# Gated cross attention and top-2 experts: normalising the probabilities while they are turned, and gathering the expert rows by a table

## The chip, the cores and the metric

The kernel runs on one core of a Trainium2 chip. The metric is the device time of one execution in microseconds (us). TensorE is called PE here, VectorE DVE, ScalarE ACT, GpSimd POOL, and SyncE SP, which only issues DMAs. The engines run side by side and meet through semaphores; each executes its own instructions in order.

## What is computed

The reference, cut to what matters (x is 8 x 112 x 256, ctx is 8 x 375 x 256, all fp32):

```python
n   = layernorm(x)                                   # the latents; normed again in the attention
q   = (norm(n) @ Wq) * 64**-0.5                      # 8 heads of 64
k   = concat(rope(norm(ctx) @ Wk), norm(n) @ Wk)     # 375 + 112 = 487 keys
v   = concat(norm(ctx) @ Wv, norm(n) @ Wv)
x1  = x + tanh(g_xattn) * (softmax(q @ k.T) @ v) @ Wo
x2  = layernorm(x1)
P   = softmax(x2 @ Wg); top 2 of 8 experts, shares P_i / (P_1 + P_2 + 1e-9)
y_e = gelu(x2 @ W1[e] + b1[e]) @ W2[e] + b2[e]       # 256 -> 1024 -> 256
out = x1 + tanh(g_ffn) * (share_1 * y_e1 + share_2 * y_e2)
```

## The kernel before

**Attention.** `frame` (L402) runs eight batches of 112 rows; each engine has its own `head` function that is called for the eight heads of a batch, and the last batch is written out by hand in `last_batch` of each engine. The work of neighbouring batches overlaps: tables such as `VALUES_AT` (L377) say at which head the late work of the batch before is done, and `prepare` lays the next batch's projections between the heads.

For one head, PE makes the scores (`scores`, L1258, two heads side by side), DVE their row maximum (`row_max`, L955), ACT the exponentials with their row sum in `total` (`exponent`, L719), and DVE 1/total (`invert`, L960). PE turns the probabilities in four pieces of 125 columns by the transposition with the identity (`transpose_probs`, L1266), ACT copies the turned ones out (`keep_prob`, L727), and PE multiplies them with the values (`values`, L1283: for a pair of heads four pieces by two heads, each head in 64 columns of its own). What comes out is heads turned, 64 channels by 112 rows, not yet divided by the total. So `values` also makes two matmuls (L1290) that spread 1/total over the same shape beside it in `po`; ACT copies the heads out of PSUM (`high_out`, L735) and DVE multiplies the copy by the spread (`scale_heads`, L964). `project_output` (L1426) multiplies the heads by Wo; DVE adds the residual (L978; L1041 for the last batch).

**Routing.** Batches are routed in three groups: six, then the seventh, then the eighth (`GROUPS`, L49). For a group PE turns the rows (`turn`, L1336), makes the logits (`logits`, L1343) and counts the rows of each expert (`place`, L1365 and L1367); DVE finds the top two (`find`), marks them, weighs them (`weigh`, L151 to L159) and computes each row's slot in the list of its expert (`place`, L165 to L168). Each expert has a region of 1024 rows in `rows_scratch`. POOL then sends every row there twice, once for each chosen expert, by an indirect DMA of 112 rows (`scatter`, L179), with the row's share and its number in two extra columns. The region was filled with blank rows before (`blank`, two DMAs of 4257 KB).

**Experts.** `experts` works on 14 tiles of 256 rows: the first of each expert and six more, which a plan of DVE (`make_plan`, L1683 to L1700) gives to the experts that have more rows. SP loads the rows of a tile (`load_rows`, L1546) and the weights three experts ahead (`load_weights`, L1553 and L1556); for an extra tile it first reads the plan (`value_load`). PE turns the rows (`turn_rows`, L1779), multiplies by W1 (`up`, L1794 to L1796: three products of high and low parts) and by W2 (`down`, L1832 to L1834). ACT splits rows and weights into high parts (`high_rows` L1644, `high_up` L1630, `high_down`) and computes the gelu (L1621); DVE makes the low parts (`low_rows` L1704, `split_hidden`, `low_up`, `low_down`). The product times the row's share goes to `yv` (`out_rows`, half on DVE, L1733, half on ACT), and POOL adds it to the output by an indirect DMA (`add`, L1601). Before the first tile the biases b2 are added to the residual rows by four products (L1769, `add_bias` L1513), and the low parts of the first expert's W2 are made (`low_down_first`, L1519).

Of the kernel before, what the change touches and what calls it, by code (L numbers as in the profile page):

```python
# [44 lines left out]
XROWS = E * REGION + T  # L45
ROW = D + 2
# [39 lines left out]
class Router:  # L86
# [6 lines left out]
    def __init__(self, keep, sem):  # L93
# [8 lines left out]
        self.slots = keep("slots", [M, 2, B], I32)  # L102
        self.step = Steps(sem("router_step"))
        self.top_done, self.found, self.left_done, self.rexp_done, self.hits_done, self.gated = (
            sem(n) for n in ("top_done", "found", "left_done", "rexp_done", "hits_done", "gated"))
        self.base_done, self.pnorm_done = sem("base_done"), sem("pnorm_done")
        self.slot_done, self.slots_done, self.scattered, self.tables_set = (
            sem(n) for n in ("slot_done", "slots_done", "scattered", "tables_set"))
# [36 lines left out]
    def weigh(self, dve, rows1, rows2, gates, n):  # L145

        c = GROUPS[n]
        count = c.stop - c.start
        red = self.red
        dve.wait_ge(self.rexp_done, n + 1)  # L150
# [5 lines left out]
        self.step(dve, dve.tensor_tensor(self.share[:, :, c], self.left[:, c, 0:2].rearrange("q b k -> q k b"),  # L156
                                         red[:, 2:3, c].broadcast_to([M, 2, count]), ALU.mult))
        dve.tensor_scalar(rows1[:, c, D], self.share[:, 0, c], gates[0:M, 1:2], None, ALU.mult).then_inc(self.gated, 1)
        dve.tensor_scalar(rows2[:, c, D], self.share[:, 1, c], gates[0:M, 1:2], None, ALU.mult).then_inc(self.gated, 1)  # L159
# [10 lines left out]
    def spread(self, dve):  # L170

        dve.wait_ge(self.slots_done, len(GROUPS))
        shares = self.share[:].rearrange("q k (b a) -> q k b a", a=1).broadcast_to([M, 2, B, E])
        self.step(dve, dve.tensor_tensor(self.both[:], self.sel[:], shares, ALU.mult))
        dve.tensor_tensor(self.pnorm[:], self.both[:, 0], self.both[:, 1], ALU.add).then_inc(self.pnorm_done, 1)

    def scatter(self, pool, rows_dram, rows1, rows2, b):
        for c, rows in enumerate((rows1, rows2)):
            pool.indirect_dma_start(out=rows_dram, out_offset=bass.IndirectOffsetOnAxis(  # L179
                ap=self.slots[:, c, b:b + 1], axis=0), in_=rows[:, b, :], in_offset=None) \  # L180
                .then_inc(self.scattered, 16)


def build_program(nc, x, ctx, g_xattn, g_ffn, gamma_x, beta_x, gamma_l, beta_l, wq, wkv, wo,
                  wg, w1, b1, w2, b2, rope, out):
    rows_dram = nc.dram_tensor("rows_scratch", [XROWS, ROW], F32).ap()
    with ExitStack() as whole:
# [13 lines left out]
        rows1 = keep("rows1", [M, B, ROW])  # L201
        x2 = rows1[:, :, 0:D]
        rows2 = keep("rows2", [M, B, ROW])
        blank = keep("blank", [P, 2, ROW])

# [4 lines left out]
        def sem(name):  # L210
# [8 lines left out]
                  rows_dram, blank, rows1, rows2, router, beside, **weights)  # L219
        of_experts = experts(nc, sem, over_at, beside, w1, b1, w2, b2, out, rows_dram, x_all, rows1, rows2, router, ident, gates, w1s, w2s, w1n, w2n, wide, deep,  # L220
# [30 lines left out]
def attention(nc, sem, x, ctx, g_xattn, g_ffn, gamma_x, beta_x, gamma_l, beta_l, wq, wkv, wo, rope,  # L251
              wg, w1, w2, x_all, x2, tokh, tokl, wg_t, wg_c, ident, gates, neg_half, ws, wn, w1s, w2s, w1n, w2n, wide, deep,
              rows_dram, blank, rows1, rows2, router, beside, w1_loaded, w2_loaded, w1h_done, w1l_done, w2h_done, w2l_done, filled):


    with ExitStack() as st:
# [16 lines left out]
        krot = sb("krot", [JR, 2, INNER])  # L273
        krow = sb("krow", [JR, JT, INNER])
        ctx_t = sb("ctx_t", [JR, 2, JT, D])
        kcos, ksin = krot[:, 0], krot[:, 1]
# [18 lines left out]
        cf = sb("cf", [P, JT, KD, JR])  # L295
# [7 lines left out]
        out_t, heads = sb("out_t", [P, HP, M]), sb("heads", [P, HP, M])  # L303
        lf = [w[:].rearrange("p a m -> p (a m)") for w in (out_t, heads)]
# [11 lines left out]
        centred, last_copied = sem("centred"), sem("last_copied")  # L316
        affine_tr, affine_done = sem("affine_tr"), sem("affine_done")
        turned, tokf_done, logit_done = sem("turned"), sem("tokf_done"), sem("logit_done")
        row_copied, x1_kept = Tally(sem("row_copied"), 1), Tally(sem("x1_kept"), 1)
# [20 lines left out]
        inv_done = tally("inv_done", H)  # L340
        ptr_done, probt_done = tally("ptr_done", H), tally("probt_done", H)
        av_done, out_done, heads_done = tally("av_done", HP), tally("out_done", HP), tally("heads_done", HP)
# [25 lines left out]
        column_sums = pv[:, B * E:(B + 1) * E]  # L368

# [4 lines left out]
        TABLES = E + 6  # L374
# [68 lines left out]
        def sync(sp):  # L443
# [23 lines left out]
            sp.wait_ge(blank_set, 3)  # L467
            for n in range(2):
                sp.dma_start(rows_dram.rearrange("(a s p) c -> s p a c", s=2, p=P)[n],
                             blank[:, n:n + 1, :].broadcast_to([P, XROWS // T, ROW])).then_inc(filled, 16)  # L470
# [6 lines left out]

        def gpsimd(pool):
            for c in (crstd_done, cl_done, rope_done, krow_done, orstd_done, row_copied, x1_kept):
                c.start(pool)  # L480
# [14 lines left out]
            def set_tables():  # L495
# [9 lines left out]
                for rows in (rows1, rows2):  # L505
                    pool.iota(rows[:, :, D + 1].bitcast(I32), pattern=[[M, B]], base=0, channel_multiplier=1) \
                        .then_inc(set_, 1)

            def latents(s):
# [4 lines left out]
                if s == 11:  # L514
                    pool.memset(blank[:], 0.0).then_inc(blank_set, 1)
                    pool.wait_ge(blank_set, 1)
                    for n in range(2):
                        pool.iota(blank[:, n, D + 1:D + 2].bitcast(I32), pattern=[[0, 1]], base=TOK + n * P,
                                  channel_multiplier=1).then_inc(blank_set, 1)
# [916 lines left out]
def experts(nc, sem, over_at, beside, w1, b1, w2, b2, out, rows_dram, x_all, rows1, rows2, router, ident, gates, w1s, w2s, w1n, w2n, wide, deep,  # L1436
            w1_loaded, w2_loaded, w1h_done, w1l_done, w2h_done, w2l_done, filled):

    with ExitStack() as st:
# [148 lines left out]
        def gpsimd(pool):  # L1588
# [16 lines left out]
            for i in range(TILES):  # L1605
                add(i)
# [280 lines left out]
```

## Time and profile before

| | |
|---|---|
| median of 3 runs | 477.19 us (474.48 to 477.88) |
| the profiled execution | 477.8 us |
| its span, first to last instruction | 475.5 us |
| busy: PE, DVE, ACT, POOL | 429.6, 293.2, 267.3, 206.1 us |
| mean granted PE clock | 0.959 |
| moved by DMA | 55.10 MB |

In a timeline a row is an instruction or a run of equal ones: start in the span, duration, engine, line, operation, the tile written and those read, the number of records, and in brackets the idle time before it and who ended it. PE's matmuls are pipelined, so the distance of two starts tells what one costs. A granted clock of 1.00 is PE at 2.4 GHz, 0.50 is 1.2 GHz.

### The profile page before, as it was taken

What the parts mean: (1) busy time and instruction counts of PE and PEld (TensorE: products, weight loads), DVE (VectorE), ACT (ScalarE), POOL (GpSimd) and SP (SyncE); (2) the same over time, 40 slices, a digit from 0 to 9 for tenths busy, and PEclk for the clock granted to TensorE, in tenths of its full rate; (3) what the DMA queues carried; (4) which work ended last, traced back from release to release, by engine and by line L of the source; (5) the groups of instructions that cost most, each with busy time, mean ns of one, the idle gap of its engine ahead of it and who ended that gap; (6) DMA issues with size and microseconds to landing.
All of it is one profiled execution on the core that took longest, in us unless ns stands there. A gap on an engine that the chain in (4) does not pass through costs nothing.

```text
span 475.5 us, 9180 instructions
## 1 busy us (share of the span) xinstructions
PE 429.6 (90%) x3169; PEld 363.0 (76%) x3169; DVE 293.2 (62%) x717; ACT 267.3 (56%) x569; POOL 206.1 (43%) x209
## 2 busy tenths in 40 slices
PE   1799978999999999999989538999999999999993
PEld 1788755777777777777767423989999999999993
DVE  4654843465463737363447246698888888788861
ACT  2541164848575766757565212556666666666640
POOL 3342035555666566575540741014444444234443
PEclk9999998999999999999999865799999999999997
DMA  7300010000000089920820244946876767784223
GB/s 233 103 2 32 1 33 0 27 10 8 26 2 32 0 254 227 235 52 1 291 73 2 78 161 149 304 141 187 243 222 196 231 182 205 224 249 106 46 27 39
DMA packets 41830, 55.10 MB, mean 116 GB/s; under 512 B 1729, under 2 KB 37137, under 8 KB 41792
## 3 DMA queue, kind: packets, MB, share of 16 engines
q1 hardware_dynamic: 36816, 48.88, 33.7%
q0 software_dynamic: 4960, 5.72, 7.4%
q8 instruction: 22, 0.36, 0.3%
q14 instruction: 16, 0.13, 0.1%
q10 hardware_dynamic: 16, 0.00, 0.0%
HBM read 39.45 MB, written 15.16 MB: 115 GB/s over the span
## 4 chain that ended last, share of the span: by engine, by line
PE 63%; POOL 12%; DVE 9%; issue 7%; DMA 3%; ACT 3%; another core or an unknown queue 1%; POOLq 1%; ACTq 0%; SPq 0%; DVEq 0%
PE ph L1794 5%; PE ph L1795 5%; PE ph L1796 5%; PE sc L1258 5%; PE py L1832 4%; PE py L1833 4%; PE py L1834 4%; PE po L1283 4%; PE pt L1266 4%; POOL krot L434 3%; POOL krow L440 3%; POOL krot L430 3%; PE pk L1112 3%; PE pk L1113 2%; PE pk L1114 2%
## 5 line engine op out<-in xcount | busy, mean ns | idle before, releaser
L1601 POOL DMA_INDIRECT out<-yv,xt x28 | 62.1, 2217 | 120.5 <-DVE yv L1733 116.3
L1621 ACT ACTIVATE hf<-ph,b1t 128x256 f32<-128x256 f32 x112 | 47.1, 472 | 51.8 <-PE ph L1796 51.1
L955 DVE TENSOR_REDUCE negmax<-sc 112x1 f32<-112x487 f32 x64 | 39.6, 660 | 59.0 <-PE sc L1258 58.9
L727 ACT COPY probt<-pt 125x448 f32<-125x448 f32 x64 | 34.2, 537 | 44.3 <-PE pt L1266 44.3
L719 ACT ACTIVATE prob<-sc,negmax 112x487 f32<-112x487 f32 x64 | 42.2, 664 | 22.4 <-DVE negmax L955 22.3
L1283 PEld LDWEIGHTS po<-probt,vals 125*64 125x64 f32 (+1 forms) x512 | 25.5, 139 | 22.1 <-issue 18.9
L1715 DVE TENSOR_TENSOR hl<-hf,hh 128x512 fp32r<-128x512 f32 x56 | 38.8, 693 | 1.9
L1713 DVE CAST hh<-hf 128x512 fp32r<-128x512 f32 x56 | 24.2, 432 | 23.8 <-ACT hf L1621 23.0
L1266 PEld LDWEIGHTS pt<-ident,prob 112*125 112x125 f32 x256 | 35.0, 188 | 5.0 <-issue 2.2
L1266 PE MATMUL pt<-ident,prob 112*125 112x112 f32 x256 | 37.8, 271 | 0.0
L1258 PE MATMUL sc<-keys,queries 64*112 64x488 f32 x128 | 35.1, 626 | 1.3 <-ACT keys L687 1.0
L430 POOL TENSOR_TENSOR krot<-krow,rope_t 125x512 f32<-125x512 f32 x21 | 26.7, 1271 | 18.9 <-ACT krow L675 18.7
L1794 PE MATMUL ph<-th,wide_h 128*128 128x256 f32 x112 | 32.9, 294 | 1.5 <-DVE tl L1704 1.5
L1283 PE MATMUL po<-probt,vals 125*64 125x112 f32 (+1 forms) x512 | 32.4, 270 | 1.1 <-issue 0.9
L1795 PE MATMUL ph<-tl,wide_h 128*128 128x256 f32 x112 | 32.8, 293 | 0.0
L538 POOL TENSOR_TENSOR cl<-cf,ch 128x500 fp32r<-128x500 f32 (+1 forms) x16 | 15.8, 990 | 39.1 <-ACT ch L669 39.1
L1796 PE MATMUL ph<-th,wide_l 128*128 128x256 f32 x112 | 32.6, 291 | 0.0
L1832 PE MATMUL py<-deep_h,hh 128*128 128x256 f32 x112 | 32.0, 286 | 0.0
L1833 PE MATMUL py<-deep_l,hh 128*128 128x256 f32 x112 | 31.4, 280 | 0.0
L1834 PE MATMUL py<-deep_h,hl 128*128 128x256 f32 x112 | 31.4, 280 | 0.0
L1795 PE MATMUL ph<-tl,w1h_odd 128*128 128x256 f32 x112 | 31.4, 280 | 0.0
L1794 PE MATMUL ph<-th,w1h_odd 128*128 128x256 f32 x112 | 31.4, 280 | 0.0
(305 smaller groups left out, 1284.0 us busy)
## 6 DMA issues: line engine op xcount, KB each, us to landing
w_first<-in_L_ffn_W SPq DMA_DIRECT2D x10, 1024.0 KB
w_next<-in_L_ffn_W SPq DMA_DIRECT2D x10, 1024.0 KB, 8.2
rows_scratch<-blank SPq DMA_DIRECT2D x2, 4257.0 KB, 32.6
w_third<-in_L_ffn_W SPq DMA_DIRECT2D x8, 1024.0 KB
xt<-rows_scratch SPq DMA_DIRECT2D x14, 258.0 KB, 2.7
ctx_t<-in_ctx SPq DMA_DIRECT2D x8, 375.0 KB
w_first<-in_L_xattn_Wkv SPq DMA_DIRECT2D x1, 1024.0 KB, 8.3
x_all<-in_x SPq DMA_DIRECT2D x2, 448.0 KB, 4.3
```

The source lines that it names most:

```text
L719: act.activation(prob[:, prob_at(h), 0:JA], sc[h % 2][0:M, 0:JA], ACT.Exp, bias=negmax[:, h % 2:h % 2 + 1], accum_out=total[:, p, h:h + 1] ...
L1258: pe.matmul(sc[u][0:M, 0:JP], queries[r, p, a], keys[r, p, a], start=True, stop=True, tile_position=(u * DH, 0)).then_inc(score_done.sem, 1)
L1266: last = pe.transpose(pt[h % 2][0:JR, j * M:(j + 1) * M], prob[:, prob_at(h), j * JR:(j + 1) * JR], ident[0:M, 0:M])
L1283: pe.matmul(po[r, 0:M], vals[0:rows, p, j, a * P + u * DH:a * P + (u + 1) * DH], probt[0:rows, a % 2, j, u], start=j == 0, stop=j == NT - ...
L1601: pool.indirect_dma_start(out=out, out_offset=bass.IndirectOffsetOnAxis(ap=xt[i % 3][:, n, D + 1:D + 2].bitcast(I32), axis=0), in_=yv[:, i ...
L1621: last = act.activation(hf[:, n % 3, u], ph[n % 3][:, u * T:(u + 1) * T], ACT.Gelu, bias=b1t[:, col])
L1794: pe.matmul(dst, w1h[p][:, k, c], th[:, p, k], start=k == 0, stop=False)
L1795: pe.matmul(dst, w1h[p][:, k, c], tl[:, p, k], start=False, stop=False)
L1796: last = pe.matmul(dst, w1l[p][:, k, c], th[:, p, k], start=False, stop=k == KD - 1)
L1832: pe.matmul(dst, hh[:, n % 3, u, c], w2h[p][:, f], start=f == 0, stop=False)
L1833: pe.matmul(dst, hh[:, n % 3, u, c], w2l[p][:, f], start=False, stop=False)
L1834: last = pe.matmul(dst, hl[:, n % 3, u, c], w2h[p][:, f], start=False, stop=f == FB - 1)
```

## The change

It does three things.

The probabilities are turned by a plain matmul instead of a transposition, and the identity on its moving side is replaced by `scaled`, the identity with 1/total on its diagonal, which DVE makes for each head (`scale_ident`). PE waits for it where it waited for the exponentials. The two spreading matmuls, the copy `out_t` and DVE's multiplication of the heads are gone; ACT copies from PSUM to `heads`.

The rows aren't scattered. SP stores each normed row once (`store_rows`) with its eight shares, one column for each expert (`store_weights`). A table `where` of 128 x 66 row numbers, one column for each block of 128 rows, is computed: DVE and POOL make for each group a 0/1 matrix of lanes and a matrix of lines that holds row numbers (`split`, `blocks`, `lanes`, `lines`), PE sums their products (`list_rows`, 16 matmuls), and DVE turns the sum into row numbers, with blank ones where it is zero (`finish`). POOL gathers a tile's 256 rows by two indirect DMAs (`gather`): those of three tiles before the first addition, then those of one more tile after each tile's additions. The additions to the output use the same table. For the extra tiles the table goes through a DRAM copy, from which SP loads six pieces after the plan.

Around the first tile: the transposed shares are four pieces of 16 rows, tanh(g_ffn) is in the shares already, two of the four bias products stay before the rows of the first tile, one follows their turning and one the first group of products; two bias additions and both halves of `low_down_first` stand inside DVE's work on tile 0. In `out_rows` the share's column depends on the expert, so for extra tiles DVE reads the plan.

The core of the diff:

```diff
 def transpose_probs(t, p, h):
-    pe.wait_ge(exp_done.sem, exp_done.at(t, p, h + 1))
+    pe.wait_ge(scaled_done.sem, scaled_done.at(t, p, h + 1))
     pe.wait_ge(probt_done.sem, probt_done.at(t, p, h - 1))
     for j in range(NT):
-        last = pe.transpose(pt[h % 2][0:JR, j * M:(j + 1) * M],
-                            prob[:, prob_at(h), j * JR:(j + 1) * JR], ident[0:M, 0:M])
+        last = pe.matmul(pt[h % 2][0:JR, j * M:(j + 1) * M], prob[:, prob_at(h), j * JR:(j + 1) * JR],
+                         scaled[:, prob_at(h)], start=True, stop=True)
 def values(t, p, a):
...
-    pe.wait_ge(inv_done.sem, inv_done.at(t, p, 2 * a + 2))
-    for u in range(2):
...
-        last = pe.matmul(po[r, M:2 * M], inv[:, p, h:h + 1].broadcast_to([M, DH]), ident[0:M, 0:M],
-                         start=True, stop=True, tile_position=(0, u * DH))
-def scale_heads(t, p, a):
-    dve.tensor_tensor(heads[:, a, :], out_t[:, a, :], po[:, M:2 * M], ALU.mult).then_inc(heads_done.sem, 1)
+def scale_ident(t, p, h):
+    dve.wait_ge(inv_done.sem, inv_done.at(t, p, h + 1))
+    dve.tensor_scalar(scaled[:, prob_at(h)], ident[0:M, 0:M], inv[:, p, h:h + 1], None, ALU.mult) \
+        .then_inc(scaled_done.sem, 1)
 def high_out(t, p, a):
-    act.copy(out_t[:, a, :], po[:, 0:M]).then_inc(out_done.sem, 1)
+    act.copy(heads[:, a, :], po[:, 0:M]).then_inc(heads_done.sem, 1)
-def scatter(self, pool, rows_dram, rows1, rows2, b):
-    for c, rows in enumerate((rows1, rows2)):
-        pool.indirect_dma_start(out=rows_dram, out_offset=bass.IndirectOffsetOnAxis(
-            ap=self.slots[:, c, b:b + 1], axis=0), in_=rows[:, b, :], in_offset=None) \
-            .then_inc(self.scattered, 16)
+def list_rows(n, k, batches):
+    for i in batches:
+        last = pe.matmul(list_sums, router.lane_hot[n][:, k, i], router.line_hot[n][:, k, i],
+                         start=(n, k, i) == (0, 0, 0), stop=(n, k) == (LAST, 1))
+def gather(i):
...
+    for n in range(T // P):
+        pool.indirect_dma_start(out=xt[i % 3][:, n, :], out_offset=None, in_=rows_dram,
+                                in_offset=bass.IndirectOffsetOnAxis(ap=places(i, n), axis=0)) \
+            .then_inc(xt_loaded[i % 3][n], 16)
 # SP, experts
+sp.wait_ge(router.where_done, 1)
+sp.dma_start(list_dram, router.where[:]).then_inc(list_stored, 16)
 sp.wait_ge(*over_at["projected"])
+for n in range(T // P):
+    sp.wait_ge(xt_loaded[1][n], 16)
 load_expert(2)
-load_rows(0, slice(0, T))
-load_rows(1, slice(REGION, REGION + T))
 sp.wait_ge(b2_added, B // 2)
 sp.dma_start(out[0:TOK, :].rearrange("(b m) d -> m b d", b=B), x_all[:]).then_inc(out_set, 16)
+sp.wait_ge(list_stored, 16)
+sp.wait_ge(plan_done, 2)
+for i in range(EXTRA):
+    at = sp.value_load(plan[0:1, 1, i:i + 1], min_val=0, max_val=COLS - T // P)
+    sp.dma_start(xi[:, i], list_dram[:, bass.ds(at, T // P)]).then_inc(xi_loaded, 16)
+for i in range(3, TILES):
+    load_expert(i)
```

How the orders stand. First PE between a pair of heads in the loop: scores, values, the spreading, then projections. Before:

```order
L1258 MATMUL sc<-keys,queries 112x488 [waits exp_done]
L1258 MATMUL sc<-keys,queries 112x488
L1278 REGISTER_ALU [waits probt_done]
L1283 MATMUL po<-probt,vals 64x112 [waits heads_done]
L1283 MATMUL po<-probt,vals 64x112 x7
L1290 MATMUL po<-ident,inv 64x112 [waits inv_done]
L1290 MATMUL po<-ident,inv 64x112
L1112 MATMUL pv<-wide_h,ch 125x512 [waits vals_done]
```

and now:

```order
L1314 MATMUL sc<-keys,queries 112x488 [waits exp_done]
L1314 MATMUL sc<-keys,queries 112x488
L1334 REGISTER_ALU [waits probt_done]
L1339 MATMUL po<-probt,vals 64x112 [waits heads_done]
L1339 MATMUL po<-probt,vals 64x112 x7
L1168 MATMUL pv<-wide_h,ch 125x512 [waits vals_done]
```

The two rows that made the spread are gone; the pieces of `transpose_probs` keep their place, but wait for `scaled`. Second PE from the counts of the last group to the first products of the experts, before:

```order
L1377 MATMUL pk<-base,ones 112x8 [waits slots_done]
L1378 MATMUL pk<-hit,ones 112x8
L1759 MATMUL pm<-ident,b1rows 128x64 [waits esmall_loaded]
L1762 MATMUL pm<-ident,pnorm 64x112 [waits b1t_done,pnorm_done]
L1769 MATMUL pm<-b2x,pT 112x512 [waits b2_loaded,pT_done]
L1769 MATMUL pm<-b2x,pT 112x512
L1769 MATMUL pm<-b2x,pT 112x512 [waits b2_added] x2
L1779 MATMUL pxt<-ident,xt 128x128 [waits xt_loaded0]
L1779 MATMUL pxt<-ident,xt 128x128 x3
L1794 MATMUL ph<-th,wide_h 128x256 [waits tl_done,w1l_done]
```

and now, behind the last products of the list and the counts (`pm` holds the biases, `pT` the turned shares):

```order
L1851 MATMUL pm<-ident,b1rows 128x64 [waits esmall_loaded]
L1854 MATMUL pm<-ident,pnorm 16x112 [waits pnorm_done]
L1854 MATMUL pm<-ident,pnorm 16x112 x3
L1865 MATMUL pm<-b2x,pT 112x512 [waits b2_loaded,b1t_done,pT_done]
L1865 MATMUL pm<-b2x,pT 112x512
L1875 MATMUL pxt<-ident,xt 128x128 [waits xt_loaded0_0]
L1875 MATMUL pxt<-ident,xt 128x128
L1875 MATMUL pxt<-ident,xt 128x128 [waits xt_loaded0_1]
L1875 MATMUL pxt<-ident,xt 128x128
L1865 MATMUL pm<-b2x,pT 112x512 [waits b2_added]
L1890 MATMUL ph<-th,wide_h 128x256 [waits tl_done,w1l_done]
```

The rows of the first tile are turned after two bias products instead of four, piece by piece as the two gathers land. Third DVE in the same place, before:

```order
L1029 TENSOR_TENSOR wide_l<-w_first,wide_h 128x1024 [waits w1h_done]
L1513 SCALAR_TENSOR_TENSOR x_all<-pm,gates,x_all 112x512 [waits b2_done]
L1519 TENSOR_TENSOR deep_l<-w_first,deep_h 128x1024 [waits w2h_done]
L1513 SCALAR_TENSOR_TENSOR x_all<-pm,gates,x_all 112x512 [waits b2_done]
L1519 TENSOR_TENSOR deep_l<-w_first,deep_h 128x1024 [waits w2h_done]
L1513 SCALAR_TENSOR_TENSOR x_all<-pm,gates,x_all 112x512 [waits b2_done]
L1534 TENSOR_TENSOR count<-pk,base 1x8 [waits slot_done,ptables_set]
L1513 SCALAR_TENSOR_TENSOR x_all<-pm,gates,x_all 112x512 [waits router_step,b2_done]
L1704 TENSOR_TENSOR tl<-pxt,th 128x512 [waits th_done]
L1713 CAST hh<-hf 128x512 [waits gelu_done]
```

and now:

```order
L1078 TENSOR_TENSOR wide_l<-w_first,wide_h 128x1024 [waits w1h_done]
L1598 TENSOR_TENSOR count<-pk,base 1x8 [waits slot_done,ptables_set]
L1589 TENSOR_TENSOR x_all<-pm,x_all 112x512 [waits router_step,b2_done]
L1589 TENSOR_TENSOR x_all<-pm,x_all 112x512 [waits b2_done]
L1780 TENSOR_TENSOR tl<-pxt,th 128x512 [waits th_done]
L1820 TENSOR_TENSOR deep_l<-w_first,deep_h 128x1024 [waits w2h_done]
L1589 TENSOR_TENSOR x_all<-pm,x_all 112x512 [waits b2_done]
L1789 CAST hh<-hf 128x512 [waits gelu_done]
L1791 TENSOR_TENSOR hl<-hf,hh 128x512 [waits hh_done]
L1820 TENSOR_TENSOR deep_l<-w_first,deep_h 128x1024 [waits w2h_done]
L1589 TENSOR_TENSOR x_all<-pm,x_all 112x512 [waits b2_done]
L1796 TENSOR_TENSOR w1l_odd<-w_next,w1h_odd 128x1024 [waits w1h_done]
```

One bias addition and one half of the low weights have moved behind the low part of the tile's rows, and the other half and the last addition behind the split of the first hidden rows, ahead of the low weights of the second expert.

## Rows read from the trace of the kernel before

**Rows 1.** windows: us, PE, PEld, DVE, ACT, POOL busy (instructions), clock, DMA, GB/s

```profile
98.00:124.00 26.00, 25.82 (x196) 19.38 (x194) 13.74 (x47) 17.55 (x45) 15.48 (x15) 1.00 0.05 17
285.00:298.00 13.00, 10.22 (x20) 4.48 (x21) 8.38 (x16) 2.97 (x4) 1.89 (x2) 0.50 0.52 162
298.00:315.00 17.00, 17.00 (x126) 17.00 (x126) 12.69 (x31) 10.11 (x18) 0.00 (x0) 0.84 0.86 276
```

**Rows 2.** timeline of PE in one batch: start us, us, line, operation, records, idle before

```profile
111.47 0.59 PE L1266 MATMUL pt<-ident,prob 112*125 112x112 f32 x4
112.14 0.65 PE L1222 MATMUL pk<-ident,krow 125*128 125x125 f32 x4
...
114.73 0.99 PE L1283 MATMUL po<-probt,vals 125*64 125x112 f32 x16
115.55 0.36 PE L1290 MATMUL po<-ident,inv 112*64 112x112 f32 x4
...
116.11 0.59 PE L1266 MATMUL pt<-ident,prob 112*125 112x112 f32 x4
116.53 0.50 PE L1112 MATMUL pk<-wide_h,ch 128*125 128x512 f32 x1
```

**Rows 3.** the page's groups: busy us, mean ns | idle before

```profile
L1266 PE MATMUL pt<-ident,prob 112*125 112x112 f32 x256 | 37.8, 271 | 0.0
```

**Rows 4.** timeline of PE in the first batch

```profile
73.47 0.65 PE L1222 MATMUL tp<-ident,krow 125*128 125x125 f32 x4 [2.45 <-POOL krow L440]
```

**Rows 5.** timeline of PE from the last values to the first expert product

```profile
266.09 0.39 PE L1290 MATMUL po<-ident,inv 112*64 112x112 f32 x4
...
271.80 3.76 PE L1426 MATMUL po<-wof,heads 128*112 128x256 f32 x8 [4.83 <-issue]
...
287.87 7.16 PE L1769 MATMUL pm<-b2x,pT 64*112 64x512 f32 x8 [0.36 <-DVE pT L1525]
...
297.58 0.55 PE L1794 MATMUL ph<-th,wide_h 128*128 128x256 f32 x1 [1.49 <-DVE tl L1704]
```

**Rows 6.** timeline of ACT, transition and third tile

```profile
271.19 0.25 ACT L735 COPY out_t<-po 128x112 f32<-128x112 f32 x1 [4.65 <-remote]
...
324.72 1.05 ACT L1630 CAST w1h_odd<-w_first 128x1024 fp32r<-128x1024 f32 x1
```

**Rows 7.** timeline of DVE, transition and first tile

```profile
279.74 0.48 DVE L1041 SCALAR_TENSOR_TENSOR x_all<-po,gates,x_all 112x256 f32<-112x256 f32 x1 [4.37 <-remote]
...
292.42 1.22 DVE L1519 TENSOR_TENSOR deep_l<-w_first,deep_h 128x1024 fp32r<-128x1024 f32 x1
...
295.08 0.75 DVE L1513 SCALAR_TENSOR_TENSOR x_all<-pm,gates,x_all 112x512 f32<-112x512 f32 x1 [0.72 <-PE pm L1769]
...
314.15 0.15 DVE L1700 TENSOR_TENSOR plan<-line,gap 1x6 int32<-1x6 f32 x1
```

**Rows 8.** timeline of POOL, transition

```profile
276.42 0.94 POOL L179 DMA_INDIRECT rows_scratch<-rows,slots  x1 [0.30 <-issue]
...
286.29 0.94 POOL L179 DMA_INDIRECT rows_scratch<-rows,slots  x1 [1.61 <-DVE slots L168]
287.54 0.94 POOL L179 DMA_INDIRECT rows_scratch<-rows,slots  x1 [0.30 <-issue]
```

**Rows 9.** timeline of SP's queue: transition and an extra tile

```profile
290.25 0.88 SPq L1546 DMA_DIRECT2D xt<-rows_scratch  x2
...
372.74 0.38 SPq L1546 DMA_DIRECT2D xt<-rows_scratch  x1
373.89 0.38 SPq L1553 DMA_DIRECT2D w_first<-in_L_ffn_W  x1
```

**Rows 10.** what PE waited for from 297 us on: us, times, longest

```profile
PE py L1832 <- DVE yv L1733: 1.1, 1, 1.1
PE pxt L1779 <- DMA xt<-rows_scratch: 0.8, 1, 0.8
```

**Rows 11.** DMA issues from 306 to 318 us: KB each, us to landing

```profile
w_next<-in_L_ffn_W SPq DMA_DIRECT2D x2, 1024.0 KB, 5.5
```

More of the change, by code:

```diff
@@ new lines, in blocks, with lanes @@
+    def blocks(self, dve, n):
+        c = GROUPS[n]
+        count = c.stop - c.start
+        dve.wait_ge(self.split_done, 2 * n + 2)
+        columns = self.column[:].rearrange("q (a b j) -> q a b j", a=1, b=1).broadcast_to([M, 2, count, BLOCKS])
+        block = self.block[:, :, c].rearrange("q k (b a) -> q k b a", a=1).broadcast_to([M, 2, count, BLOCKS])
+        dve.tensor_tensor(self.named[:, :, c], columns, block, ALU.is_equal).then_inc(self.block_done, 1)
+    def lanes(self, dve, n, ks, c):
+        count, k, first = c.stop - c.start, ks.stop - ks.start, GROUPS[n].start
+        dve.wait_ge(self.split_done, 2 * n + 2)
+        lanes = self.lane[:].rearrange("q (a b p) -> q a b p", a=1, b=1).broadcast_to([M, k, count, P])
+        low = self.low[:, ks, c].rearrange("q k (b a) -> q k b a", a=1).broadcast_to([M, k, count, P])
+        dve.tensor_tensor(self.lane_hot[n][:, ks, c.start - first:c.stop - first], lanes, low, ALU.is_equal) \
+            .then_inc(self.lanes_done, 1)
@@ new lines, in lines @@
+    def lines(self, eng, step, n):
+        c = GROUPS[n]
+        count = c.stop - c.start
+        eng.wait_ge(self.block_done, n + 1)
+        names = self.name[:, c].rearrange("q (k b a) -> q k b a", k=1, a=1).broadcast_to([M, 2, count, BLOCKS])
+        step(eng, eng.tensor_tensor(self.named[:, :, c], self.named[:, :, c], names, ALU.mult))
+        for k in range(2):
+            eng.tensor_tensor(self.line_hot[n][:, k].rearrange("q b (e j) -> q b e j", e=E),
+                              self.sel[:, k, c].rearrange("q b (e j) -> q b e j", j=1).broadcast_to([M, count, E, BLOCKS]),
+                              self.named[:, k, c].rearrange("q b (e j) -> q b e j", e=1).broadcast_to([M, count, E, BLOCKS]),
+                              ALU.mult).then_inc(self.lines_done, 1)
@@ L572, in late_rstd @@
                     keep_x1(*batch)
-            def copy_rows(t, p):
-                row = bass.ds(2 * t + p, 1)
-                pool.wait_ge(x2_done.sem, x2_done.at(t, p, 1))
-                pool.tensor_copy(rows2[:, row, 0:D].rearrange("q a d -> q (a d)"),
-                                 x2[:, row, :].rearrange("q a d -> q (a d)")).then_inc(row_copied.sem, 1)
-            def late_copy(t, p, h, previous):
-                for n, batch in due(OUTPUT_AT[2:3], h, (t, p), previous):
-                    copy_rows(*batch)
-            def scatter_rows(first, last):
-                for b in range(first, last):
-                    router.scatter(pool, rows_dram, rows1, rows2, b)
             def head(t, p, h, previous, following, after):
@@ L1601, in add @@
                     pool.indirect_dma_start(out=out, out_offset=bass.IndirectOffsetOnAxis(
-                        ap=xt[i % 3][:, n, D + 1:D + 2].bitcast(I32), axis=0), in_=yv[:, i % 2, n, :],
+                        ap=places(i, n), axis=0), in_=yv[:, i % 2, n, :],
                         in_offset=None, compute_op=ALU.add).then_inc(added, 16)
+            for i in range(3):
+                gather(i)
             for i in range(TILES):
                 add(i)
+                if i + 3 < TILES:
+                    gather(i + 3)
         def scalar(act):
             act.copy(w2h[0][:, GRP:], w2s[:, GRP:]).then_inc(w2h_done, 1)
+            act.wait_ge(ptr_done, 1)
+            act.copy(pT[:].rearrange("q n m -> q (n m)"), pm[1][0:2 * E, 0:B // 2 * M]).then_inc(pT_done, 1)
             act.wait_ge(b1t_done, 1)
@@ L1841, in tensor @@
                     down(i - 1, 2)
+                else:
+                    bias(3)
                 up(i, 1)
```

387 lines of the change are left out of this document (223 added, 164 removed).

## The prediction

> **What bounds the kernel now.** I read the windows by stage first, then the timeline of each engine at the places that the change touches, and last the waits of TensorE (PE) among the experts. From 98 to 124 us, one batch of attention and a little more, PE is busy for 25.82 of 26.00 us at granted clock 1.00, VectorE (DVE) for 13.74 and ScalarE (ACT) for 17.55 [rows 1]. Attention is therefore priced by what PE issues, and edits on the others are hidden while they stay short. Between attention and experts it is a chain of short steps: the last `values` ends at 266.48 (266.09 + 0.39) and the first product of the experts starts at 297.58 [rows 5], 31.1 us in which the clock falls to 0.50 [rows 1]. The 14 expert tiles are PE's again: its two longest waits there after the first tile's start are 1.1 and 0.8 us [rows 10].
>
> The profiled execution took 477.8 us (span 475.5, 2.3 around it); the median of the three runs is 477.19. The sum is made against 477.8. A difference of 1%, 4.8 us, is about what a measurement of this kernel can tell from no change.
>
> **Attention, the turning of the probabilities.** All 256 transpositions (64 heads by 4 pieces; one record each [rows 3]) become plain fp32 matmuls with the same weights (125 columns) and as many moving columns (112). Four transpositions take 0.42 us (116.11 to 116.53), 0.105 each [rows 2]. The nearest plain fp32 matmul is in `values`: 8 matmuls leave 16 records, two for each, in 0.82 us (114.73 to 115.55), 0.0513 a record [rows 2]. There two heads stand side by side in 64 columns each, so that two records run at a time, and one alone takes 0.1025. A piece with 125 columns has no room beside it, so a plain piece costs 2 x 0.1025 = 0.205, that is +0.100, and 256 x 0.100 = +25.6 us. Bounds: if each of the two records took as long as a transposition, +0.105 and +26.9; if the two overlapped as the pairs of `values` do, 2 x 0.0513 = 0.1025, and the edit were free. I take the first, since the columns leave no room for the overlap, and keep the free end as a small chance.
>
> The Trainium skill bears on this. The rows show one record for a transposition and two for a plain fp32 matmul, hence a factor near two [rows 2, 3]. "TensorE: Matmul & The Clock Gate", section Terms, says that trn2's transpose mode is four times faster for FP32. By the factor of the rows the edit is +25.6 us, by four it would be +80.6.
>
> **Attention, what goes.** The product that spread 1/total over the head rows (L1290) ran 4 matmuls' records in each of 32 calls. At the pace of `values` 4 x 0.0513 = 0.205 us, so 32 x 0.205 = -6.6 us. The bounds are the span of the row itself, 0.36 us with the ends of the pipeline in it [rows 2], so -11.5, and half of my value, -3.3. DVE loses L964 and gets two diagonals of 112x112 for each pair; ACT copies straight to `heads`; POOL loses the copy of a row. DVE idles nearly half of the window [rows 1], so I cost these at nothing; if the diagonals came late they would hold each transposition, since PE now waits for DVE behind ACT, and 0.1 us each time would be 64 x 0.1 = 6.4.
>
> PE also waits today for things that don't get later with a slower PE. The four transpositions at 111.47 are followed at 112.14, 0.67 later instead of 0.42, because the rotated keys aren't there [rows 2]: 0.25 in each of 8 batches, -2.0. In the first batch it waits 2.45 us for them [rows 4]; two heads' extra 0.8 us disappear there. Sum of attention: 25.6 - 6.6 - 2.8 = **+16.2 us**.
>
> **The transition.** Before, POOL scatters the rows of six batches in twelve DMAs, the last from 276.42 [rows 8]. While they run, what PE has finished is heard late: `values` ends at 266.48, ACT goes on at 271.19 after 4.65 us put down to "remote" [rows 6]; the output projection starts at 271.80, ends at 275.56, and DVE adds it at 279.74 after 4.37 us of the same [rows 5, 7]. Less 0.2 us for each handover that is 4.5 + 4.0 = 8.5 us, and the projection ran at half clock, 3.76 us [rows 5], 1.9 more than at full. That makes 10.4 us. The change has no scatters; the places are found with 16 small matmuls and DVE and POOL steps, most of them before the last residual. I take the delay as the burst's doing, since the later pairs of scatters (286.29, 287.54) are followed by no wait of this kind, and let it go. What is late next is the list.
>
> From the end of `values` as zero: copy 0.3, projection 1.9, so the residual is added at 2.45 (against 13.3 before). From there to the first scatter was 279.74 to 286.29, 6.55 us [rows 7, 8], and the same steps stand in the new program: 9.0. In its place come the last group's lane and line tables, their matmuls, and the two DVE steps that make the list: some twelve short steps at 0.25 us each, an estimate from DVE's short rows of 0.15 to 0.48 us [rows 7], +3.0 (bounds 2 and 5). The first gather then starts at 12.0, the second 1.25 later, and lands 2.7 us after its start as the last scatter did (287.54 to SP's load at 290.25 [rows 8, 9]): 15.95. The turning and splitting of the rows take 2.55 as before (end of the bias products, 287.87 + 7.16 = 295.03, to 297.58 [rows 5]). The first product starts at 18.5. The SP load, 2.65 us, and the bias products on the path are gone. 18.5 against 31.1 is **-12.6 us** (bounds -10.6 and -14).
>
> **The experts.** In the new order DVE makes the second half of the low weights (1.22) and the last bias addition (0.75 [rows 7]) inside tile 0, where it is what PE waits for: PE's wait for `yv` is 1.1 us [rows 10]. Both come whole, +2.0; the last bias product on PE lies beside them. SP now does six reads of the plan with a small DMA each before it may load expert 3. One read and issue takes 1.15 us (372.74 to 373.89 [rows 9]), so six take 6.9. The plan ends at 314.3 [rows 7], the weights are issued 6.9 later at 321.2, and land 5.5 us after that [rows 11], at 326.7, where ACT casts them at 324.72 [rows 6]. It holds the next gelu for 2 us, and with it `yv` and the products behind. I take +1.2, between all hidden (0) and all of it on the path (2), nearer to the path since `yv` is already waited for. The load of tile rows that PE waits 0.8 us for [rows 10] is replaced by a gather issued three tiles ahead: -0.8. POOL gathers two blocks a tile behind its additions; I cost that at nothing, since those rows are turned two tiles later. The bounds of the three are -0.8 and +4. Sum: **+2.4 us**.
>
> **Sum.** 477.8 + 16.2 - 12.6 + 2.4 = **483.8 us**, slower by 1.3%.
>
> **Rivals.**
> *The delay stays.* Nothing in the trace names its cause; only PE's signals are late, DVE's and ACT's aren't. If the wait belongs to that place of the program (the code of PE that follows, say) the 10.4 us come back: 494.2 us. Against it: it ends soon after the last of twelve scatters.
> *A new burst.* Six gathers start in a row at 12.0 and last until 12.0 + 6 x 1.25 = 19.5. The projection was heard 2.4 us after the end of the last scatter (276.42 + 0.94, 279.74). If the gathers act so, the turned rows of the first tile are heard at 21.9 instead of 17.3 (15.95 and some 1.3 for the turning): +4.6, 488.4 us. For it: the same kind of DMA on the same queue; against it: half as many.
> *Not slower, the clock.* Half clock begins in the stalls of PE. If the shorter transition has no idle stretch long enough, it stays at 1.00. In 298 to 315 the clock is 0.84 [rows 1], 17 x 0.16 = 2.7 us lost in the first tile; and the turns, logits, counts, list products and transpositions of the chain, about 3.3 us longer at half clock, shrink as well: 483.8 - 6.0 = 477.8 us. It decides from the point where the clock reads 1.00 through the first tile. For it: PE has the list products in its gaps; against it: it still waits some 5 us for the first gather, and 4.83 us were enough idle before [rows 5].
> *The factor of four.* If a plain piece cost as much as four transpositions, the edit were 256 x 3 x 0.105 = +80.6 and the time 483.8 + 80.6 - 25.6 = 538.8 us; that is the rule of the page named above. Against it stand the two records of each plain fp32 matmul and their pace.
> *The turning is free.* 483.8 - 25.6 = 458.2 us.
>
> **How the numbers follow.** Forecast 0.48, its own range 478 to 489 (prices 0.1 either way, list 2 to 5, experts). The delay stays 0.13; a new burst 0.18; clock kept 0.15; factor of four 0.02; free 0.04. The range 475 to 494 leaves out less than 2 in 10. Faster by over 1% (under 473.0): the free case and a little of the clock's, 0.07. Within 1% (to 482.6): the rest of the clock's and nearly half of the forecast's, 0.33. Slower by over 1%: 0.60.
>
> **What would show it.** Right: two records for each turned piece and a period of a batch longer by 2 us; no L1290; the residual added within 3 us of the last `values`; about 18 us from there to the first product; a wait of ACT or PE in the third tile. Wrong: a batch that takes no longer than before, a "remote" wait at the projection with no scatter near it, or waits of the transpositions for the diagonal.

## The result

The changed kernel takes 494.16 us (median of 10 runs, 488.82 to 496.87), the kernel before 475.90 beside it (474.26 to 477.88). It is slower by 18.3 us, about three times the 6.0 that were forecast (to 483.8), and the median lies just outside the stated range (475 to 494). Two of the ten runs, and the profiled execution with 497.5 us, are in a slower state, without which the median is 492.6 us and the ratio 1.035 (95% interval 1.031 to 1.039), so the stages below tell where the time went and the medians how much.

| us of the span | before | after | difference | forecast |
|---|---|---|---|---|
| start to end of the last values | 266.5 | 282.4 | +15.9 | +16.2 |
| from there to the first product of the experts | 31.1 | 19.8 | -11.3 | -12.6 |
| from there to PE's last instruction | 170.2 | 184.3 | +14.1 | +2.4 |
| from there to the end | 7.7 | 9.2 | +1.5 | 0 |

So attention and the transition came as worked out, and the loss is among the experts. First the turning, in the page's groups of the changed kernel (busy us, mean ns, idle before), the answer to [rows 3]:

```profile
L1322 PE MATMUL pt<-scaled,prob 112*125 112x112 f32 x512 | 65.8, 272 | 1.2 <-DVE scaled L1014 1.1
```

512 records for the 256 pieces, two for each. The timeline of PE in one batch, the answer to [rows 2]:

```profile
108.18 1.02 PE L1322 MATMUL pt<-scaled,prob 112*125 112x112 f32 x8
109.04 0.59 PE L1278 MATMUL tp<-ident,krow 125*128 125x125 f32 x4
...
117.55 0.99 PE L1339 MATMUL po<-probt,vals 125*64 125x112 f32 x16
118.47 0.43 PE L1251 MATMUL tp<-ident,ctx_t 125*128 125x125 f32 x2
```

The eight records of four pieces take 0.86 us (108.18 to 109.04) where the four transpositions took 0.42, and `values` is followed 0.92 us after its start where it was 1.11 with the spread (114.73 to 115.84 in the kernel before). That is 64 x 0.44 = 28.2 and 32 x 0.19 = 6.1. A batch is 1.95 us longer: the first `values` of two neighbouring ones start at 104.39 and 131.74, in the kernel before at 102.52 and 127.92. For the diagonal (L1014) PE waits once, 1.1 us.

The transition on PE, the answer to [rows 5]:

```profile
281.44 0.99 PE L1339 MATMUL po<-probt,vals 125*64 125x112 f32 x16
...
282.89 1.98 PE L1502 MATMUL po<-wof,heads 128*112 128x256 f32 x8
...
298.83 1.50 PE L1875 MATMUL pxt<-ident,xt 128*128 128x128 f32 x4
...
302.23 0.58 PE L1890 MATMUL ph<-th,wide_h 128*128 128x256 f32 x1
```

and what ACT and DVE do there, answering [rows 6, 7]:

```profile
282.61 0.23 ACT L792 COPY heads<-po 128x112 f32<-128x112 f32 x1
...
300.36 0.59 ACT L1718 CAST th<-pxt 128x512 fp32r<-128x512 f32 x1 [3.75 <-PE pxt L1875]
```

```profile
284.91 0.48 DVE L1090 SCALAR_TENSOR_TENSOR x_all<-po,gates,x_all 112x256 f32<-112x256 f32 x1
```

The projection starts 0.5 us after the last values, at full clock, 1.98 us long, and DVE adds it at 284.91, as PE ends (282.89 + 1.98 = 284.87). No wait for "remote", a releaser that the profile does not know, is left. The turned rows of the first tile are copied at 300.36, 0.03 after PE ends them, while POOL's six gathers still run.

Now the experts. What PE waits for from 300 us on, in all, times and longest, answering [rows 10]:

```profile
PE pxt L1875 <- DMA xt<-rows_scratch,xi: 4.7, 4, 2.1
PE pxt L1875 <- DMA xt<-rows_scratch,where: 4.6, 5, 1.3
PE py L1928 <- DVE yv L1814: 2.7, 2, 2.4
```

Nine waits for gathered rows, 9.3 us, where one load cost 0.8. POOL's timeline and PE's show one of them whole:

```profile
351.97 2.31 POOL L1669 DMA_INDIRECT out<-yv,where  x1 [7.39 <-DVE yv L1814]
354.58 2.44 POOL L1669 DMA_INDIRECT out<-yv,where  x1 [0.30 <-issue]
357.33 1.38 POOL L1658 DMA_INDIRECT xt<-rows_scratch,where  x1 [0.30 <-issue]
359.02 1.50 POOL L1658 DMA_INDIRECT xt<-rows_scratch,where  x1 [0.30 <-issue]
```

```profile
363.63 0.41 PE L1875 MATMUL pxt<-ident,xt 128*128 128x128 f32 x2 [0.61 <-DMA xt<-rows_scratch,where]
364.64 0.44 PE L1875 MATMUL pxt<-ident,xt 128*128 128x128 f32 x2 [0.60 <-DMA xt<-rows_scratch,where]
```

The two additions of tile 2 start at 351.97, when `yv` is there, and hold POOL until 357.0; the two gathers for tile 5 stand behind them and are through at 360.5. PE wants the first at 363.0 and the second after it, and goes on at 363.63 and 364.64. The view of the line L1658 gives the time from issue to landing of all 28 gathers (minimum, median, maximum):

```profile
DMA to landing us min/median/max: 2.7/5.6/7.7
```

In the median a gather lands 5.6 us after its issue, twice the 2.7 that I took from the scatter at a quiet place [rows 8, 9]. What the waits bring with them stands in the windows (columns as in [rows 1], the clock the third number from the end):

```profile
316.00:328.00 12.00, 9.64 (x84) 9.41 (x83) 11.37 (x30) 6.88 (x14) 2.84 (x2) 1.00 0.12 11
340.00:352.00 12.00, 12.00 (x94) 12.00 (x94) 7.92 (x12) 6.62 (x13) 3.70 (x5) 0.88 1.08 356
364.00:376.00 12.00, 11.40 (x98) 11.36 (x98) 9.36 (x14) 7.00 (x12) 5.39 (x4) 1.00 0.76 218
412.00:424.00 12.00, 9.78 (x71) 9.37 (x70) 7.02 (x11) 5.96 (x11) 6.88 (x4) 0.86 0.61 165
436.00:448.00 12.00, 9.54 (x69) 9.02 (x68) 7.35 (x10) 5.38 (x12) 6.99 (x5) 0.86 0.57 144
```

Behind the long waits (two together each: 2.4 us before 338.3, 2.2 before 415.0, 2.5 before 442.7) the clock falls to half for a while, 0.86 to 0.88 in the mean; behind the short ones (1.2 us, at 363 to 365) it stays at 1.00. It also stays there behind a single wait of 2.4 us, the longest for `yv`, which ends at 324.1, so the length alone doesn't decide.

### The profile page after: what moved, and what is told of

The parts are those of the page before. It is cut to its first block, busy times and chain, and to the rows that moved or that the text cites. A ratio compares the mean times of both kernels' runs of the same rounds, so it can differ in the third digit from the quotient of the medians.

```text
span 495.8 us, 9563 instructions
## 1 busy us (share of the span) xinstructions
PE 453.5 (91%) x3332; PEld 387.5 (78%) x3332; DVE 303.8 (61%) x756; ACT 267.2 (54%) x568; POOL 221.7 (45%) x224
## 4 chain that ended last, share of the span: by engine, by line
PE 66%; DVE 10%; DMA 8%; POOL 7%; issue 5%; ACT 2%; DVEq 0%; POOLq 0%; ACTq 0%
PE pt L1322 11%; PE sc L1314 7%; PE po L1339 6%; POOL out L1669 5%; DMA xt<-rows_scratch,where 4%; PE pk L1168 3%; PE po L1502 3%; DMA xt<-rows_scratch,xi 3%; PE pv L1168 3%; PE pk L1169 3%; PE pk L1170 3%; PE ph L1890 3%; PE ph L1892 3%; PE py L1928 2%; PE ph L1891 2%
## 5 line engine op out<-in xcount | busy, mean ns | idle before, releaser
L1322 PEld LDWEIGHTS pt<-scaled,prob 112*125 112x125 f32 x512 | 63.0, 189 | 6.3 <-DVE scaled L1014 2.9
L1322 PE MATMUL pt<-scaled,prob 112*125 112x112 f32 x512 | 65.8, 272 | 1.2 <-DVE scaled L1014 1.1
L1669 POOL DMA_INDIRECT out<-yv,where x16 | 33.7, 2106 | 58.1 <-DVE yv L1814 55.7
L1669 POOL DMA_INDIRECT out<-yv,xi x12 | 24.1, 2005 | 36.6 <-DVE yv L1814 34.8
L1791 DVE TENSOR_TENSOR hl<-hf,hh 128x512 fp32r<-128x512 f32 x56 | 38.9, 695 | 1.9
L615 POOL TENSOR_TENSOR cl<-cf,ch 128x500 fp32r<-128x500 f32 (+1 forms) x16 | 15.9, 992 | 51.3 <-ACT ch L726 51.3
L1928 PE MATMUL py<-deep_h,hh 128*128 128x256 f32 x112 | 33.3, 297 | 0.0
L1929 PE MATMUL py<-deep_l,hh 128*128 128x256 f32 x112 | 32.4, 290 | 0.0
L1930 PE MATMUL py<-deep_h,hl 128*128 128x256 f32 x112 | 32.4, 290 | 0.0
L1928 PE MATMUL py<-w2h_odd,hh 128*128 128x256 f32 x104 | 29.7, 286 | 2.7 <-DVE yv L1814 2.7
```

Source lines behind the costliest of these rows:

```text
L1322: last = pe.matmul(pt[h % 2][0:JR, j * M:(j + 1) * M], prob[:, prob_at(h), j * JR:(j + 1) * JR], scaled[:, prob_at(h)], start=True, stop=True)
L1669: pool.indirect_dma_start(out=out, out_offset=bass.IndirectOffsetOnAxis(ap=places(i, n), axis=0), in_=yv[:, i % 2, n, :], in_offset=None, ...
L1791: dve.tensor_tensor(hl[:, n % 3], hf[:, n % 3], hh[:, n % 3].bitcast(F32), ALU.subtract) \
L1928: pe.matmul(dst, hh[:, n % 3, u, c], w2h[p][:, f], start=f == 0, stop=False)
```

## The experiments

Theory A: the gathers of tile i+3 stand on POOL behind the additions of tile i, which come in tile i+1, and the rows are turned in tile i+2; that is one tile, and additions, gathers and landing together take longer. Theory B, its rival: the gathers are late because SP, held by six reads of the plan, loads the weights late and in a bunch that fills the DMA engines. Beside them stand the price of the turning and the cause of the delay that had left the transition.

**Gathers ahead of the additions**

```diff
 for i in range(TILES):
+    if i + 3 < TILES:
+        pool.wait_ge(y0_done, i + 1)
+        pool.wait_ge(y1_done, i + 1)
+        gather(i + 3)
     add(i)
-    if i + 3 < TILES:
-        gather(i + 3)
```

> The changed kernel with one edit: POOL issues the gathers of tile i+3 ahead of the additions of tile i instead of behind them. Theory A (the gathers stand behind two additions on POOL and have one tile until they are turned, so they land late, PE idles and its clock falls): the waits of PE for gathered rows, 9.3 us, go to under 1 us, the half clock after them too, and the time falls from 494.2 by 10 to 14 us, to 480 to 484 us. Theory B (the gathers are slow because the weights are loaded late and in a bunch, whoever issues them first): less than 4 us, 490 to 494 us.

Measured: 483.99 us (482.69 to 484.67), ratio to before 1.018 (95% interval 1.015 to 1.021; the brackets behind the ratios below are such intervals). POOL now issues the gathers first:

```profile
347.50 1.02 POOL L1658 DMA_INDIRECT xt<-rows_scratch,where  x1 [3.65 <-DVE yv L1816]
348.83 0.97 POOL L1658 DMA_INDIRECT xt<-rows_scratch,where  x1 [0.30 <-issue]
350.11 1.62 POOL L1669 DMA_INDIRECT out<-yv,where  x1 [0.30 <-issue]
352.03 1.79 POOL L1669 DMA_INDIRECT out<-yv,where  x1 [0.30 <-issue]
```

and no wait of PE for gathered rows is left in the view of waits, only three for `yv` (and 0.2 us put down to issue):

```profile
PE py L1930 <- DVE yv L1816: 3.5, 3, 2.3
```

The windows that had half clock read 1.00:

```profile
340.00:352.00 12.00, 12.00 (x106) 12.00 (x105) 10.43 (x16) 8.23 (x16) 7.16 (x5) 1.00 1.07 363
412.00:424.00 12.00, 12.00 (x105) 11.92 (x104) 10.57 (x15) 8.38 (x16) 5.42 (x5) 1.00 0.81 224
```

From the first product to PE's last instruction it is 170.0 us, as in the kernel before (170.2). Theory A holds; one order on POOL was worth 10.2 us by the medians, 8.6 counted from 492.6.

**Only SP's order mended, gathers left behind**

```diff
+for i in range(3, 6):
+    load_expert(i)
 sp.wait_ge(list_stored, 16)
 sp.wait_ge(plan_done, 2)
 ...
-for i in range(3, TILES):
+for i in range(6, TILES):
     load_expert(i)
```

> The changed kernel with only the order of SP's loads mended (experts 3 to 5 before the reads of the plan); the gathers stay behind the additions. Theory A: the gathers still have one tile and PE still waits for them in several tiles; 494.2 less 1 to 4 us, 490 to 493 us. Theory B (bunched, late weight loads make the gathers late): the waits for gathered rows go, 482 to 485 us.

Measured: 493.24 us (490.21 to 494.79), ratio 1.031 (1.023 to 1.038). PE's waits for gathered rows are 8.3 us still:

```profile
PE pxt L1877 <- DMA xt<-rows_scratch,where: 6.0, 6, 1.6
PE pxt L1877 <- DMA xt<-rows_scratch,xi: 2.3, 3, 1.1
```

With the old turning put back (the run "undone" below) they are 7.2 us, in an execution of 484.9. Theory B falls as the cause of the late gathers.

**The turning undone, and the turning alone.** Undone: transposition with `ident`, the two spreading matmuls, `out_t` and `scale_heads` put back into the changed kernel, with `scale_heads` in the last batch where the new order of DVE left room. Alone: `scaled` and the heads copied in the kernel before, which scatters as ever.

> The changed kernel with the first part undone: transposition with the plain identity, the product that spreads 1/total, the copy and the multiplication of the heads; the table and the gathers stay. Both theories price the turning at the 16 us that the last values end later, so 494.2 - 16 = 478 us (476 to 480). If the late gathers depend on how attention ends (the rival that the two parts interact), it is more than 4 us off that.

> The kernel before with the turning by the scaled identity alone; rows are scattered as before. By the price of attention 476 + 16 = 492 us (490 to 494), with the late signals of PE at the end of attention still there. If these late signals were absorbed by the slower attention, 482 to 485 us.

> Old turning and gathers ahead of the additions, with the table. Theory A: 494.2 - 16 - 12 = 466 us (463 to 469), faster than both kernels. Theory B: 475 to 478 us.

Measured: undone 485.23 us (ratio 1.022, 1.018 to 1.026), not 478; alone 490.33 (ratio 1.032, 1.029 to 1.035) beside 476.06, +14.3; undone with the gathers first 472.47, not 466 (ratio 0.994, 0.990 to 0.997). Two of three missed by 6 to 7 us, so something else came in with the old turning. The last one's trace shows it, on PE's timeline:

```profile
263.54 0.41 PE L1398 MATMUL tp<-ident,x 112*128 112x112 f32 x2 [2.63 <-DVE x L1041]
263.88 1.76 PE L1345 MATMUL po<-probt,vals 125*64 125x112 f32 x16
265.43 0.59 PE L1352 MATMUL po<-ident,inv 112*64 112x112 f32 x4
265.95 0.92 PE L1405 MATMUL pv<-wg_t,qall 128*112 128x8 f32 x4
266.80 1.76 PE L1345 MATMUL po<-probt,vals 125*64 125x112 f32 x16
```

PE idles 2.63 us for the normed rows of the batch before (DVE's L1041). DVE makes them behind the weighing of the first group, which ends at 262.8, and a PE that turns faster gets there first:

```profile
261.58 0.77 DVE L163 TENSOR_TENSOR red<-red,left 112x6 f32<-112x6 f32 x1
...
262.61 0.23 DVE L165 SCALAR_TENSOR_TENSOR share<-left,gates,red 112x12 f32<-112x12 f32 x1
263.00 0.49 DVE L1041 TENSOR_SCALAR x<-x1row,omean,orstd 112x256 f32<-112x256 f32 x1 [0.15 <-DVE share L165]
```

Behind the wait `values` takes 1.76 us for the 0.99 of elsewhere; the granted clock is 0.50 from 264 to 274. The next run moves that one step of DVE:

```diff
+output(*before, 2)
 place(NEXT - 1)
 ...
 router.weigh(dve, gates, GROUPS[0], 1)
 dve.sem_inc(router.share_done, 1)
-output(*before, 2)
```

> Old turning, the table, gathers ahead of additions, and the rows of the batch before normed ahead of the weighing in the last batch; nothing else. If the 3 to 7 us by which undoing the turning fell short of 16 came from DVE's order in the last batch (PE idle 2.6 us, half clock behind it), 484.0 - 15.5 = 468.5 us (467 to 470). If the turning itself costs only 11 to 12 us, 472 to 473 us.

Measured: 468.89 us (467.49 to 469.66), ratio 0.984 (0.979 to 0.989). The turning costs 484.0 - 468.9 = 15.1 us (14.3 where it was put in alone), the table and the gathers in good order gain 7.9 (468.89 beside 476.76). The same step of DVE was not moved with the new turning, where PE waits 0.9 us for it, so the price of the turning may be larger by up to that much.

**What is left in the first tiles**

> Gathers ahead of the additions, and SP loads experts 3 to 5 before it reads the plan for the six pieces of the table. The late weights of expert 3 held ACT 2.1 us and PE 1.07 us in the third tile of the kernel with gathers first: if they are what is left there, 484.0 - 1 = 483 us and that wait is gone; if something else holds the third tile, 484 us.

> As the kernel that loads experts 3 to 5 first, and DVE makes the plan after the second tile instead of the first. PE's wait for yv in the second tile, 2.6 us, is put down to the 3.1 us of the plan on a DVE that also has the moved low weights and bias: 483 - 2.5 = 480.5 us (479.5 to 482). If the moved work alone holds it, 482 to 483 us.

(The two waits named there, 2.6 and 1.07 us, are those of PE's weight loads, which the rows give as 2.6 and 1.03; its matmuls wait 2.3 and 0.8.) The first is the gathers first with SP's order as above, the second also makes the plan after the second tile (`if i == 1: make_plan()`). Measured: 482.93 (480.89 to 483.42; ratio 1.015, 1.010 to 1.021) and 481.82 (479.17 to 483.75; ratio 1.014, 1.008 to 1.020). Each median falls by 1 us, which can hardly be told from the spread of its runs. In the trace of the first the wait in the third tile is gone, as expected; in that of the second the wait for `yv` in the second tile, 2.3 us, is gone and one of 1.4 us stands in the third, where the plan is now: more than half of the wait moved with it.

**All of it, with the old turning**

> Old turning, the table, gathers ahead of additions, experts 3 to 5 loaded first, the plan after the second tile, and in the last batch the rows of the batch before normed ahead of the weighing (PE idled 2.6 us for them in the old turning with the table, and ran at half clock behind it). 472.5 - 3.5 for the experts - 2.6 - about 4 for the clock = 462 us (460 to 466). If the clock falls all the same, 466 to 467 us.

Measured: 465.23 us (463.38 to 468.36), ratio 0.979 (0.975 to 0.984): faster than both kernels, by 2.1% (1.6 to 2.5) and by 5.9% of the medians.

**Twelve unused indirect DMAs.** POOL, in the changed kernel, when it has the shares of the first group:

```diff
 router.spread(pool, router.pool_steps, GROUPS[0])
+for b in range(6):
+    for c in range(2):
+        pool.indirect_dma_start(out=idle_dram, out_offset=bass.IndirectOffsetOnAxis(
+            ap=router.slots[:, c, b:b + 1], axis=0), in_=x2[:, b, :], in_offset=None) \
+            .then_inc(router.idled, 16)
```

> The changed kernel with twelve scatters that nothing uses, put where POOL has the shares of the first group: 112 rows of 1 KB each, to a DRAM area of their own. Theory C (the burst of scatters makes PE's signals late): while they run, DVE adds the last projection some 4 us after PE ends it, where it is under 0.1 us in the changed kernel, and ACT resumes late after the last values. Theory D (the delay belonged to the old program at that place): DVE adds within 0.3 us; only POOL's own steps are late. The time rises in both, since POOL's line tables come behind the scatters: 500 to 512 us.

> The changed kernel with the same twelve unused scatters, but 64 bytes a row instead of 1 KB. If the late signals of PE come from the bytes, they are gone (DVE and ACT resume within 0.3 us of PE's ends at the two places where they came 1.6 and 3.3 us late); if from the issue of many indirect DMAs in a row, they stay over 1 us at least once.

> The changed kernel with twelve unused gathers at the same place, 64 bytes a row, from DRAM to SBUF. If any run of indirect DMAs makes PE's signals late, they come over 1 us late at least once as with the small scatters; if only scatters do, all come within 0.3 us, as beside the six gathers of the changed kernel.

Measured once each: 508.64, 501.89 and 500.81 us. The late signals are back in all three, though not where theory C looked for the longest: with the 1 KB scatters DVE adds the projection in time (287.96, PE's end 287.93), with 64 bytes a row, scattered or gathered, 1.4 us late (285.43, PE's ends 284.05 and 284.07). ACT and DVE in the run with 1 KB:

```profile
284.07 0.25 ACT L798 COPY heads<-po 128x112 f32<-128x112 f32 x1 [1.59 <-remote]
```

```profile
284.80 0.17 DVE L173 TENSOR_TENSOR both<-sel,pk 112x16 f32<-112x16 f32 x1 [1.97 <-remote]
...
293.37 0.17 DVE L127 MAX8 top<-pv 112x8 f32<-112x8 f32 x1 [3.55 <-remote]
```

PE had ended the last values at 282.18, the slot products at 282.78 and the logits at 290.05, so the three came 1.9, 2.0 and 3.3 us late. With 64 bytes a row, scattered or gathered, DVE hears of the logits 4.4 and 3.7 us late:

```profile
288.73 0.92 PE L1399 MATMUL pv<-wg_c,qall 128*112 128x8 f32 x4 [1.94 <-ACT qall L842]
```

```profile
294.03 0.17 DVE L127 MAX8 top<-pv 112x8 f32<-112x8 f32 x1 [6.74 <-remote]
```

```profile
293.33 0.17 DVE L127 MAX8 top<-pv 112x8 f32<-112x8 f32 x1 [6.04 <-issue]
```

(PE's ends: 288.73 + 0.92 = 289.65 in both.) With the new turning alone, where the rows are scattered, the delay stands as in the kernel before: PE ends the last values at 279.95 and the projection at 286.02, and ACT and DVE go on 3.0 and 2.6 us later:

```profile
282.95 0.25 ACT L736 COPY heads<-po 128x112 f32<-128x112 f32 x1 [2.47 <-remote]
```

```profile
288.64 0.48 DVE L1041 SCALAR_TENSOR_TENSOR x_all<-po,gates,x_all 112x256 f32<-112x256 f32 x1 [2.80 <-remote]
```

So a run of indirect DMAs on POOL makes some of PE's signals late, whatever their direction and size. That the scatters made the delay of the kernel before is thereby likely, and its 8.5 us went with them. Why some signals are late and others beside them in time, and why none is late beside the six gathers, these runs don't tell.

## Why the prediction was wrong

**The step that failed** is one clause of the part on the experts: "POOL gathers two blocks a tile behind its additions; I cost that at nothing, since those rows are turned two tiles later." Counted from the addition of tile i, which starts in tile i+1, tile i+3 is turned one tile later, not two. What the runs show in place of the nothing: two additions at 2.3 to 2.4 us, two gathers at 1.4 to 1.5 and three pauses of 0.30 are 8.5 us, the last lands 5.6 after its issue, and the second gather landed 12.6 us after the additions had begun (351.97 to 364.6), where PE asked for the rows after 11.0 (at 363.0). Gathers were late by 0.9 to 2.5 us a tile, in every second tile from tile 3 to tile 11, and the half clock behind the long waits added a half to it: the stage is 14.3 us longer than with the gathers first (184.3 against 170.0), of which 9.3 are waits and some 4.8 the three windows at 0.86 to 0.88. By the medians the order of POOL alone gives back 10.2 us; with it the kernel is 7.9 us slower than the one before (483.99 beside 476.06), where 6.0 were forecast.

**A second size under it**: a gather was taken to land 2.7 us after its start, as a scatter had at a quiet place. The first six do so (2.8 in the median); over all 28 it is 5.6 in the median, 7.7 at most. The false distance alone would not have done it: with the 2.2 us of an addition and the 0.94 of a scatter in the kernel before, and a landing after 2.7, the second gather would have landed 2 x 2.2 + 0.94 + 3 x 0.30 + 2.7 = 9.0 us after the additions began, 2 us before PE asked. It took the margin of a tile away, and the sizes beside the weight loads used up the rest.

**What held.** Attention: +15.9 for +16.2. Its terms were 25.6 - 6.6 - 2.8; by the pace measured 28.2 - 6.1, and the rest, 6.2, is time that PE no longer loses behind the pieces: from the first piece of a head to PE's next instruction the rows of PE have 38.9 us in all before and 60.3 now, +21.4 and not +28.2. So the sum was in part luck: a price too low by 2.6 us met waits too low by 3.4. By the runs the turning costs 14.3 to 15.1 us, spread and waits included. The rule that I weighed, that transposing is four times faster for FP32 ("TensorE: Matmul & The Clock Gate", section Terms, of the Trainium skill), isn't what this case shows: 0.215 us for a plain piece against 0.105 is a factor of two.

Transition: 19.8 for 18.5. The steps stood where they were put: the residual at 2.5 us behind the last values (2.45), the first gather's start at 12.8 (12.0), first product 19.8; a bias product that stands between the turned rows and the first product, 1.98 us at a clock of 0.50, is part of the difference.

Experts without the late gathers: -0.2 us against +2.4. The two waits that I named are there with the gathers first, 2.3 us for `yv` in the second tile (1.1 before) and one of 0.8 in the third, which goes when the weights of expert 3 are loaded earlier:

```profile
323.56 0.39 PE L1930 MATMUL py<-w2h_odd,hh 128*128 128x256 f32 x1 [2.35 <-DVE yv L1816]
336.19 0.39 PE L1930 MATMUL py<-deep_h,hh 128*128 128x256 f32 x1 [0.79 <-DVE yv L1816]
```

The 0.8 us of the row load went as forecast, and the first 12 us of tile 0 read a clock of 0.88 where it was 0.76, worth 1.4. The last stretch, +1.5 us, I hadn't priced. With the new turning alone it is 7.6 us (7.7 in the kernel before), with the gathers first 9.2, so it came with the table and the gathers; which step makes it stays open.

**The rivals.** The delay did not stay and the six gathers made no new one; the clock fell in the transition all the same (0.50 from 288.5 to 302.2); the turning was neither four times as dear nor free. That the queue on POOL would hold the experts was not among them. The 494.2 of the rival in which the delay stays is the measured time by coincidence: that delay is gone.

## What to carry to other kernels

Where an engine issues DMAs for several purposes in one queue, count for each the distance from the instruction it stands behind to the instruction that needs it, in the tile's own time, with the landing measured under load; put what is awaited soonest first. A scaling that is free in arithmetic isn't when it turns a transposition of one record into an fp32 matmul of two: by their pace 256 pieces cost 28 us here to save products of 6, and 15 us were left of it in the time. When an edit is undone to price it, look for what the changed order of the other engines leaves idle, or the price is read too small by that.

## What was not expected of the hardware

An indirect DMA of 112 rows takes POOL 0.94 us and a pause of 0.30, the same for rows of 64 bytes and of 1 KB (twelve in 15 us), so a run of them at a quiet place is priced by its count; beside the weight loads of the experts a gather takes 1.2 us in the mean and an addition 2.1. During the runs of twelve some signals of PE reach ACT and DVE 1.4 to 4.4 us late while those of other engines and some later ones of PE come in time; what decides it stays open. And the loss by a wait of PE has two prices: 1.2 us of waiting cost 1.2, while pairs of waits of 2.2 to 2.5 us cost some 1.5 more each, since the next stretch ran in part at half clock; a single wait of 2.4 us did not.
